# Nine x buffers and an interleaved first norm, split rounding in ternary gate/up, earlier scaled C, weighted x on GpSimd

**Trace summary.** The page is one execution under the profiler, slowest core; times in us unless marked ns, Lnnn a source line. Parts: engine busy times, 40 slices in busy tenths (PEclk is TensorE's granted clock), DMA queues, the critical chain, the costliest instruction groups (busy, mean ns, idle before and its releaser), DMA issues.

```text
span 4521.3 us, 51146 instructions; the slowest of 8 cores (4495.9 to 4521.3 us)
## 1 busy us (share of the span) xinstructions
PE 3923.3 (87%) x17396; PEld 1695.4 (37%) x17396; DVE 2101.4 (46%) x2744; ACT 1232.2 (27%) x1929; POOL 291.6 (6%) x398
## 2 busy tenths in 40 slices
PE   5746999998999999999999779888888885557998
PEld 2313433343444444444444333333333331122443
DVE  2667623534111011011011676666666657669556
ACT  2222212322333343343333111111111113333334
POOL 0121010130000000000000000000000000000000
PEclk8867997799999999999999889999999995789999
DMA  7110331045999999998986028888888880335667
GB/s 148 63 61 21 66 67 28 1 93 132 257 239 236 228 231 223 227 237 220 229 222 182 19 58 144 146 142 147 146 146 144 141 120 33 93 110 150 220 196 237
DMA packets 199116, 656.18 MB, mean 145 GB/s; under 512 B 27160, under 2 KB 27480, under 8 KB 198704
## 3 DMA queue, kind: packets, MB, share of 16 engines
q1 hardware_dynamic: 144848, 488.43, 42.9%
q0 software_dynamic: 43776, 147.70, 18.6%
q10 hardware_dynamic: 10240, 16.79, 2.0%
HBM read 740.40 MB, written 25.17 MB: 169 GB/s over the span
## 4 chain that ended last, share of the span: by engine, by line
PE 53%; DMA 19%; DVE 15%; DVEq 6%; issue 4%; ACT 2%; ACTq 0%; SPq 0%; POOL 0%; POOLq 0%
PE pb L462 17%; DMA wt<-fgT 14%; PE pb L474 10%; PE pb L703 6%; PE pb L508 5%; DMA wu<-wuT 3%; PE pb L553 2%; PE pb L878 2%; DVEq L1186 2%; DVE zrun L1155 2%; DVE tqu L1111 2%; DVEq L1109 2%; DVE tqg L1111 2%; DVE td L1201 1%; PE pb L679 1%
## 5 line engine op out<-in xcount | busy, mean ns | idle before, releaser
L607 PE MATMUL pb<-xq,tqu 128*128 128x512 bf16 x2048 | 465.1, 380 | 92.5 <-DVE tqu L1111 92.3
L508 PE MATMUL pb<-z,td 128*128 128x512 bf16 x2048 | 491.6, 395 | 13.1 <-DVE tmp L1215 8.6
L607 PE MATMUL pb<-xq,tqg 128*128 128x512 bf16 x2048 | 467.5, 382 | 32.6 <-DVE utmp L1137 17.0
L462 PE MATMUL pb<-rms,wg 128*128 128x512 bf16 x2048 | 471.0, 384 | 24.9 <-DMA wu<-wuT 18.4
L462 PE MATMUL pb<-rms,wu 128*128 128x512 bf16 x2048 | 462.9, 379 | 0.0
L919 DVE TENSOR_TENSOR g<-stile,pb 128x512 bf16<-128x512 bf16 x128 | 88.1, 688 | 803.2 <-ACT stile L1460 803.2
L1510 ACT ACTIVATE p0w<-p0w 128x1024 f32<-128x1024 f32 x384 | 401.7, 1049 | 204.8 <-DMA p0w<-fgT 105.5
L474 PE MATMUL pb<-g,wd 128*128 128x512 bf16 x2048 | 445.0, 379 | 0.0
L607 PEld LDWEIGHTS pb<-xq,tqu 128*128 128x128 bf16 x2048 | 196.7, 98 | 349.9 <-issue 123.3
L1537 ACT ACTIVATE stile<-utmp 128x512 bf16<-128x512 f32 x128 | 80.6, 630 | 887.2 <-DVE utmp L1137 887.2
L607 PEld LDWEIGHTS pb<-xq,tqg 128*128 128x128 bf16 x2048 | 197.6, 98 | 290.7 <-issue 64.6
(11 more groups left out here) (238 smaller groups left out, 4039.7 us busy)
## 6 DMA issues: line engine op xcount, KB each, us to landing
fdw<-fdT SPq DMA_DIRECT2D x192, 512.0 KB, 4.5
p0w<-fgT SPq DMA_DIRECT2D x128, 512.0 KB, 18.0
p0w<-fuT SPq DMA_DIRECT2D x128, 512.0 KB, 9.7
p0w<-fdT SPq DMA_DIRECT2D x128, 512.0 KB, 9.1
wt<-fgT SPq DMA_DIRECT2D x128, 512.0 KB, 8.1
wt<-fuT SPq DMA_DIRECT2D x128, 512.0 KB, 8.1
wg<-wgT POOLq DMA_DIRECT2D x64, 512.0 KB, 6.5
wu<-wuT POOLq DMA_DIRECT2D x64, 512.0 KB, 10.8
```

The costliest lines, as they stand in the source:

```text
L462: i = e.matmul(pb[p + 4 * ni][:, 0:512], b[f"{w}{m % 2}"][:, j * 128:(j + 1) * 128], b["rms2"][:, j * T + n0:j * T + n0 + 512], start=(j = ...
L508: i = e.matmul(pb[4 + g % 2][:, 0:512], b["td"][:, p * 1024 + (j % 8) * 128:p * 1024 + (j % 8) * 128 + 128], b["z8"][:, j * T + n * 512:j ...
L607: i = e.matmul(pb[wi + 2 * ni][:, 0:512], b[f"{tq}{m % 2}"][:, j * 128:(j + 1) * 128], b["xq"][:, j * T + n0:j * T + n0 + 512], start=(j = ...
```

**Timings so far.**

| | us |
|---|---|
| median of 3 runs | 4530.72 |
| lowest of the 3 | 4521.16 |
| the profiled execution | 4522.81 |
| its span on the slowest core | 4521.3 |

**Computes.**

```python
x = x + attn(layernorm(x))     # "mixer", then an MLP of its own
x = x + ffn(layernorm(x))      # ternary MLP with Hadamard rotations

# attn(u): 
h = rmsnorm(u)
z, xBC, dt = split(h @ in_proj.T)          # 2048 + 3072 + 32 columns
x, B, C = split(silu(causal_conv4(xBC)))   # 512, 512, 2048
dt = softplus(dt + dt_bias);  dA = exp(-dt * exp(A_log))
state = state * dA + dt * x * B;  y = state . C    # over the tokens, 32 heads
h = u + rmsnorm((y + D * x) * silu(z)) @ out_proj.T
return h + (silu(n @ gate.T) * (n @ up.T)) @ down.T     # n = rmsnorm(h)

# ffn(u): bitlinear(silu(bitlinear(u, g)) * bitlinear(u, u_), d), with
def bitlinear(x, w):
    xq = quantize each token of hadamard(x) to 8 bits by its absolute maximum
    s = mean(abs(w));  wq = clip(round(w / s), -1, 1) * s
    return xq @ wq.T
```

**Patch.**

- The mixer has nine buffers for x instead of five; the resident weights load after the first x. `XT` says which buffer each of the 16 pieces of x uses.
- Sums for the halves of the own tokens are made between in-projection groups; each normed piece of VectorE alternates with convolutions, rows or weighted x.
- Scaled C is made two pieces per z group among the first z groups, instead of one per z group, each half on its own 32 partitions; the last two z groups are made inside the start of the scan.
- The weighted x of the scan is made on GpSimd instead of VectorE.
- In ternary gate/up, ScalarE computes w/s plus a large constant that rounds; VectorE subtracts it and clips, in two operations; there are four weight buffers, and Silu is written in place. The stores of the rotated result (`z8` from `stg`) are issued by GpSimd instead of ScalarE.

```diff
+    ("xt5", 132, 128, 2048, F32), ("xt6", 140, 128, 2048, F32),
+    ("xt7", 164, 128, 2048, F32), ("xt8", 172, 128, 2048, F32),
...
-    ("wt2", 185, 128, 1024, F32), ("sgn6", 189, 128, 1024, BF16),
-    ("stile6", 191, 128, 512, BF16), ("utmp", 193, 128, 512, F32),
+    ("wt2", 185, 128, 1024, F32), ("wt3", 189, 128, 1024, F32),
...
-          + [("dt" if k < 0 else "xb", k, 1, n) for k in range(-1, 8) for n in range(2)]
+          + [("dt" if k < 0 else "xb", k, 1, n) for n in range(2) for k in range(-1, 3)]
+          + [("xb", k, 1, n) for k in range(3, 8) for n in range(2)]
...
+XT = (0, 1, 2, 3, 4, 5, 6, 7, 0, 1, 2, 3, 4, 7, 8, 0)
+XLD = [XT[:q].count(XT[q]) + 1 for q in range(16)]
...
-            if i >= 3:
-                e.wait_ge(s("q_w"), i - 2)
-            e.dma_start(out=b[f"wt{i % 3}"], in_=h["fgT" if q < 2 else "fuT"][m, :, (q % 2) * 1024:(q % 2 + 1) * 1024]).then_inc(s(f"wt_ld{i % 3}"), 16)
+            if i == 3:
+                e.wait_ge(s("p5_nrm"), 32)
+            if i >= 4:
+                e.wait_ge(s("q_w"), i - 3)
+            e.dma_start(out=b[f"wt{i % 4}"], in_=h["fgT" if q < 2 else "fuT"][m, :, (q % 2) * 1024:(q % 2 + 1) * 1024]).then_inc(s(f"tw_ld{i % 4}"), 16)
...
+            if 8 <= q < 13:
+                e.wait_ge(s("x_nrm"), 4 * (q - 8) + 4)
+            elif q == 13:
+                e.wait_ge(s("x_nrm"), 32)
+            elif q == 15:
+                e.wait_ge(s("x_nrm"), 36)
+                for i in range(4):
...
+        e.wait_ge(s("in_ld3"), 16)
         e.dma_start(out=b["wdt"].rearrange("p (j c) -> p j c", j=16),
-                    in_=h["winT"][40].rearrange("p (j c) -> p j c", j=16)[:, :, 0:32]).then_inc(s("wres_ld"), 16)
+                    in_=h["winT"][40].rearrange("p (j c) -> p j c", j=16)[:, :, 0:32]).then_inc(s("wres_a"), 16)
         for k in range(8):
-            e.dma_start(out=b["wres"][:, k * 2048:(k + 1) * 2048], in_=h["winT"][16 + k]).then_inc(s("wres_ld"), 16)
-        for k in range(4):
-            self.gpsimd_ring(e, k)
+            e.dma_start(out=b["wres"][:, k * 2048:(k + 1) * 2048], in_=h["winT"][16 + k]).then_inc(s("wres_a" if k < 3 else "wres_b"), 16)
...
+        for i in range(NCH - 1):
+            e.wait_ge(s("xt_cp"), 9 + i)
+            if i >= 2:
+                e.wait_ge(s("sc_st"), 2 * (i - 1))
+            self.weighted(e, f"xtb{i % 2}", i, f"wxt{i % 2}").then_inc(s("sc_wx"), 1)
...
-        self.tensor_sums(e, 0)
-        self.tensor_sums(e, 1)
-        e.wait_ge(s("wres_ld"), 16 * 9)
-        self.tensor_groups(e, 0, 9)
-        self.tensor_sums(e, 2)
-        self.tensor_groups(e, 9, 18)
-        self.tensor_sums(e, 3)
+        self.tensor_sums(e, 0, 0, 16)
+        self.tensor_sums(e, 1, 0, 16)
+        e.wait_ge(s("wres_a"), 64)
+        for g in range(18):
+            if g == 4:
+                e.wait_ge(s("wres_b"), 80)
+            self.tensor_groups(e, g, g + 1)
+            if g % 9 < 8:
+                self.tensor_sums(e, 2 + g // 9, 2 * (g % 9), 2 * (g % 9) + 2)
...
+            if i % 2:
+                self.tensor_groups(e, 18 + i // 2, 19 + i // 2)
...
-        for k in range(32):
+        for k in range(30):
             if k:
                 self.tensor_groups(e, zg + k, zg + k + 1)
-            self.tensor_cscale(e, k)
+            if 4 <= k < 20:
+                self.tensor_cscale(e, 2 * k - 8)
+                self.tensor_cscale(e, 2 * k - 7)
...
+        r0 = 32 + 32 * n
+        e.matmul(self.pb[3 + n][:, 0:512],
+                 b["selblk"][r0:r0 + 32, blk * 128:(blk + 1) * 128], b["expL"][r0:r0 + 32, 512 * n:512 * n + 512], start=True, stop=True).then_inc(s("cs_mm"), 1)
...
+        self.tensor_groups(e, last - 2, last - 1)
         self.tensor_bc(e, 0)
+        self.tensor_groups(e, last - 1, last)
...
-        wt = b[f"wt{i % 3}"]
         if m >= 2 and q == 0:
             e.wait_ge(s("t_u"), 2 * (m - 1))
-        e.wait_ge(s(f"wt_ld{i % 3}"), 16 * (i // 3 + 1))
-        e.tensor_scalar(b["sgn6"], wt, b["abc3"][:, 3 + wi:4 + wi], None, OP.is_lt)
-        e.drain()
-        tq = b[("tqg" if wi == 0 else "tqu") + str(m % 2)]
-        e.scalar_tensor_tensor(tq[:, hf * 1024:(hf + 1) * 1024], wt, b["abc3"][:, wi:wi + 1],
-                               b["sgn6"], OP.is_gt, OP.subtract).then_inc(s("q_w"), 1)
-        e.drain()
+        e.wait_ge(s("q_r"), i + 1)
+        w, tq = b[f"wt{i % 4}"], b[("tqg" if wi == 0 else "tqu") + str(m % 2)]
+        e.tensor_scalar(w, w, MAGIC, -1.0, OP.subtract, OP.max)
+        e.drain()
+        e.tensor_single_scalar(tq[:, hf * 1024:(hf + 1) * 1024], w, 1.0, OP.min).then_inc(s("q_w"), 1)
 
     def vector_gu6(self, e):
 
@@ -1119,21 +1164,22 @@
                 self.vector_up(e, m - 1, 1)
             if m + 1 < 64:
                 self.vector_quant6(e, 4 * m + 4)
-                self.vector_quant6(e, 4 * m + 5)
             self.vector_gate(e, m, 0)
             if m + 1 < 64:
-                self.vector_quant6(e, 4 * m + 6)
+                self.vector_quant6(e, 4 * m + 5)
             self.vector_up(e, m, 0)
             if m + 1 < 64:
+                self.vector_quant6(e, 4 * m + 6)
+            self.vector_gate(e, m, 1)
+            if m + 1 < 64:
                 self.vector_quant6(e, 4 * m + 7)
-            self.vector_gate(e, m, 1)
...
-            if g == 0 and i < 7:
-                e.wait_ge(s("xt_cp"), 9 + i)
-                if i >= 2:
-                    e.wait_ge(s("sc_st"), 2 * (i - 1))
-                self.vector_wx(e, f"xtb{i % 2}", i, f"wxt{i % 2}").then_inc(s("sc_wx"), 1)
...
+        for m in range(16):
+            self.vector_normed(e, 0, m)
...
+            self.vector_normed(e, 2, m)
+            if m == 3:
+                self.vector_rows(e, 0)
+            if m == 9:
+                self.vector_rowsw(e, 0)
+            if m % 2:
+                self.vector_conv(e, 8 + m // 2)
...
+            if u == 18:
+                self.vector_rows(e, 1)
+            if u == 20:
+                self.vector_rowsw(e, 1)
...
+    def scalar_round6(self, e, i):
+
+        b, s = self.b, self.s
+        w = b[f"wt{i % 4}"]
+        wi = i % 4 // 2
+        if i == 0:
+            e.wait_ge(s("abc_rd"), 1)
+        e.wait_ge(s(f"tw_ld{i % 4}"), 16 * (i // 4 + 1))
+        e.activation(w, w, AF.Identity, bias=b["magic"][:, 0:1], scale=b["abc3"][:, 12 + wi:13 + wi]).then_inc(s("q_r"), 1)
...
-        e.activation(b["stile6"], b["utmp"], AF.Silu).then_inc(s("g_silu"), 1)
+        e.activation(b["utmp"], b["utmp"], AF.Silu).then_inc(s("g_silu"), 1)
...
+            if hn and g % 9 < 8:
+                self.scalar_squares(e, hn, 2 * (g % 9), 2 * (g % 9) + 2)
...
+        e.wait_ge(s("h2_st"), 256)
+        for m in range(64):
+            e.wait_ge(s("h128_ev"), 2 * m + 2)
+            for par in range(2):
+                e.dma_start(out=b["z8"][64 * par + m:64 * par + m + 1, :].rearrange("p (j t) -> p j t", j=64),
+                            in_=b[f"stg{m % 2}"][par:128:2, :]).then_inc(s(f"z_st{m % 2}"), 16)
```

More of the change, by code:

```diff
@@ L282, in sync_mixer @@
             hn, mq = divmod(q, 4)
[L283 to L284 removed]
+            if 8 <= q < 13:
[5 more added lines that the diff above has]
+                for i in range(4):
                     self.sync_ln_store(e, i)
[L286 to L289, removed]
             src = h["xprevT" if hn < 2 else "xT"][mq * 512:(mq + 1) * 512, 3 + 512 * (hn % 2):515 + 512 * (hn % 2)]
[L291 to L293 removed]
+            e.dma_start(out=b[f"xt{XT[q]}"].rearrange("p (k t) -> p k t", k=4),
+                        in_=src.rearrange("(k p) t -> p k t", p=128)).then_inc(s(f"in_ld{XT[q]}"), 16)
+        for i in range(4, 32):
             self.sync_ln_store(e, i)
@@ L298, in sync_mixer @@
         e.wait_ge(s("ln_rd"), 32)
-        e.dma_start(out=b["selblk"][32:64, :], in_=h["selblk"]).then_inc(s("selb_ld"), 16)
+        for k in (32, 64):
+            e.dma_start(out=b["selblk"][k:k + 32, :], in_=h["selblk"]).then_inc(s("selb_ld"), 16)
         for i in range(NCH):
@@ L387, in gpsimd_mixer @@
             q = 8 + i // 4
-            e.tensor_tensor(b[f"lnt{i % 2}"], b[f"xt{q % 5}"][:, (m % 4) * 512:(m % 4 + 1) * 512], b["rr"],
+            e.tensor_tensor(b[f"lnt{i % 2}"], b[f"xt{XT[q]}"][:, (m % 4) * 512:(m % 4 + 1) * 512], b["rr"],
                             OP.mult).then_inc(s("ln_rd"), 1)
+        e.wait_ge(s("ln_rd"), 32)
+        e.wait_ge(s("x_nrm"), 64)
+        for k in range(4):
+            self.gpsimd_ring(e, k)
         e.wait_ge(s("rw_L"), 2)
@@ L658, in tensor_mixer, with tensor_sums @@
         e.wait_ge(s("P_cp"), 1)
-        for k in range(32):
+        for k in range(30):
             if k:
                 self.tensor_groups(e, zg + k, zg + k + 1)
-            self.tensor_cscale(e, k)
+            if 4 <= k < 20:
+                self.tensor_cscale(e, 2 * k - 8)
+                self.tensor_cscale(e, 2 * k - 7)
         self.tensor_scan(e)
         self.tensor_outproj(e)
-    def tensor_sums(self, e, hn):
```

(140 more changed lines are left out.)

52 lines of the change are left out of this document (27 added, 25 removed).

**Predicted.** Neither changed stage was taken to be at a hard limit: TensorE waited for loads or alternated with VectorE. 105 + 65 + 20 + 15 = 205 us off 4530.7 gave 4325 us, 4245 to 4420 in 8 of 10 cases.

**Effect.** The kernel now needs 5.6% less time.

The changed kernel takes 4289.89 us (median of 4 runs, 4288.15 to 4295.09) against 4530.72 us before (median of 3, 4521.16 to 4581.73): the ratio of the means is 0.9442, with a 95% interval of 0.9357 to 0.9526.

The account below looks back on a forecast made before the run.

Parts of the forecast that it names:

- A fourth buffer lets the load start a quarter earlier; 105 of 127 us come back.: Ternary gate/up: TensorE gets its next block's weights in time, returning about 105 of its 127 idle us.
- the rest staying as waits for loads, because the DMA engines are already 85% busy: Ternary gate/up: what remains of the 127 idle us after about 105 return was to stay as load waits.
- VectorE's shorter pair of operations as a part of that gain.: Ternary gate/up: VectorE's 748 + 1284 ns per quarter become two operations near 748 ns, with rounding on ScalarE.
- The strongest way to the other side: the DMA engines at 0.85 are the true limit.: Ternary gate/up: fourth buffer only lengthens loads; interleaved mixer returns only 40 us; about 4490 us, no separate chance given.
- Interleaving makes VectorE the limit of the front: 65 us.: Mixer's front, 170 to 405 us: interleaving TensorE and VectorE work cuts 235 us to about 170, 65 us less.
- The nine x buffers: 20 us, an estimate without a row.: Mixer's front: the second half of x loads before the first is normed, 20 us.
- Weighted x, scaled C and the deferred z groups: 15 us together.: Mixer: the scan's weighted x, scaled C and the deferred z groups were put at 15 us together.
- its three terms: Mixer: interleaving 65 us, nine x buffers 20 us, and weighted x, scaled C and deferred z groups 15 us.
- both halves: The sum's two parts: ternary gate/up at 105 us, and the mixer at 65 + 20 + 15 us.

**Why the prediction was right, and where its sizes were off.**

The main cause of the outcome is two waits that were taken off the path, and both were shown by taking them back. The larger is the load wait of ternary gate/up: with the fourth weight buffer alone, in the kernel before, the stage fell from 1063.0 to 933.4 us from first to last product, as far as the whole change brought it (933.5); with only that buffer taken out of the changed kernel it went back up to 1075.1 us, and the kernel from 4289.89 to 4422.76 us. The other is the mixer's front, which had TensorE and VectorE work in turns: put back in sequence it cost 66.1 us at the start of the scan and 59 us of the kernel's time, and with five x buffers 48.5 and 35 us.

- *A fourth buffer lets the load start a quarter earlier; 105 of 127 us come back.* Right in mechanism, 25 us short in size: 129.5 us came back. The forecast reads a wait of some 11 us per block out of a load that took 11.65 us on the chain; VectorE's own waits for these loads were 218.6 us over 61 quarters, 3.6 us each. The step that was mis-sized is "the rest staying as waits for loads, because the DMA engines are already 85% busy". A busy share is no capacity: at 0.86 they moved 162 GB/s instead of 140, and the waits for loads in the stage came to 0.5 us.
- *VectorE's shorter pair of operations as a part of that gain.* This did not hold. With the comparisons back on VectorE (661 us busy instead of 499) the stage stayed at 933.5 us. The rounding on ScalarE earned 0.8 us, ahead of the stage (53.9 us instead of 54.7 from the first quantized activation to the first product).
- *The strongest way to the other side: the DMA engines at 0.85 are the true limit.* It fell with the same numbers, 164 GB/s at 0.87 with the buffer alone.
- *Interleaving makes VectorE the limit of the front: 65 us.* Right: from 180 to 302 us VectorE is busy 114.83 of 122 us, and the sequence put back moved the start of the scan by 66.1 us.
- *The nine x buffers: 20 us, an estimate without a row.* Too small. Taken out of the interleaved kernel they cost 48.5 us at the start of the scan, since TensorE's first group starts 13.3 us later, and its sums now stand between groups and wait 37.6 us for the own tokens' x. Forecast as separate terms, the two are in part one: undone singly, interleaving, buffers and scaled C sum to 128.4 us (66.1 + 48.5 + 13.8), where all together the start of the scan moved 121.0.
- *Weighted x, scaled C and the deferred z groups: 15 us together.* Scaled C on separate partitions alone is 13.8 us. For the weighted x no gain is to be seen: in 157 us of the scan before TensorE was busy 153.12, and in 165 us after 162.99, so VectorE's products of 2.28 us can't have held it up by more than 3.9 us in all. It was not tried alone. The z groups' deferral was not tried either.
- *What was not forecast: the scan.* Of the 121.0 us at the start of the scan 109.7 are left at its end: from first to last product of the scores it ran 201.8 us instead of 190.5. About 3 us of this is the z group that is now made behind the first scores (TensorE takes up their first product 5.0 us after VectorE began it, instead of 1.9). The rest goes with TensorE's clock, as the windows below show: with the granted clock at 0.50 for about 106 us the same scan takes 188.9 us, with about 140 us it takes 201.8. So the mixer's 109.7 us come near the 100 us of its three terms in part by luck: undone singly the parts come to 128.4 us, and what they share (7.4 us) and the longer scan (11.3 us) took that down.
- *What was not forecast: ternary down.* With what leads to it, it took 12.5 us more. Of these, 5.6 us come between ternary gate/up's last product and VectorE's first quarter of ternary down: 99.1 to 99.4 us on every core of the two kernels in which ScalarE issues the stores of the rotated result (the kernel before, and the same with the fourth buffer), 104.7 to 105.0 us on every core of the six runs in which GpSimd issues them. The chain names the reason, before and after (start us, us, what):

```profile
3719.75 10.18 DMA z<-stg
```

```profile
3473.53 15.36 POOLq L232
```

Before, the last store itself was waited for; after, all engines wait at the stage's barrier for GpSimd's drain behind its stores (L232). The stores were not put back on ScalarE alone. The other 6.9 us lie in the products of ternary down, 631.4 us from first to last start before and 638.2 after; there the eight cores differ by as much, 630.5 to 636.8 before and 631.4 to 640.7 after.

The sum was thus 205 us forecast and 241 us measured between the medians, with both halves too small and the losses in the scan and in ternary down missing.

**What to carry to other kernels.**

When the chain of waits alternates one load and the work that frees its buffer, count how long ahead of its use each load is issued and add buffers until that exceeds the landing time; making the work faster does not help while the landing time is the larger part. Check before adding a term for a faster engine whether the engine that sets the pace waits for it at all. Work that is interleaved in an in-order list hands its own waits to everything behind it, so its inputs must be early first. A store moved to another engine's list is not free either: that engine's drain then stands in front of the next barrier.

**What the runs showed of the hardware that was not expected.**

**A busy share of the DMA engines is not a rate.** In ternary gate/up they were busy 0.79 moving 141 GB/s (the changed kernel with three buffers), 0.85 moving 140 (before), 0.86 moving 162 (after) and 0.92 moving 163 (comparisons back on VectorE); in ternary down after (3943 to 4286 us) they moved 212 GB/s at a share of 0.68.

**Matmuls of 32 rows on different partitions run side by side.** Four took 1.13 us on two sets of partitions, 1.98 us on one. The Trainium skill says so in "TensorEngine Tiling (Array Packing)", Key Properties: tiles work independently and are tied to their partitions; the trace agrees: on two sets the four take 0.57 of the time that they take on one.

**VectorE slows down beside GpSimd.** The timeline of the kernel after, in the mixer's front:

```profile
259.77 3.35 DVE L1433 TENSOR_TENSOR wxp<-xtp,wT 128x2048 bf16<-128x2048 bf16 x1
...
261.51 2.74 POOL L405 TENSOR_TENSOR lnt<-xt,rr 128x512 f32<-128x512 f32 x1 [0.53 <-DMA scln<-lnt]
263.05 1.75 DVE L1368 TENSOR_TENSOR xt<-xt,mean 128x512 f32<-128x512 f32 x1
...
264.72 0.74 DVE L1359 SCALAR_TENSOR_TENSOR rm<-xt,c_wln,rrho 128x512 bf16<-128x512 f32 x1
265.00 1.58 POOL L405 TENSOR_TENSOR lnt<-xt,rr 128x512 f32<-128x512 f32 x1 [0.76 <-DVE xt L1368]
265.38 1.75 DVE L1368 TENSOR_TENSOR xt<-xt,mean 128x512 f32<-128x512 f32 x1
```

While GpSimd multiplies `lnt`, VectorE's weighted x takes 3.35 us and its subtraction 1.75 us. In the run with the front in sequence, where the weighted x begins after GpSimd's last `lnt`, all eight took 2.29 us; after the change they sum to 24.1 us instead of 18.3. So interleaving pays 5.8 us of its gain back here. The subtraction, whose shortest is 0.68 us, slows beside `lnt` in both orders. The Trainium skill's "GPSIMD Engine Reference", 1. Specifications, says that GpSimd shares its SBUF interfaces with VectorE, with contention for VectorE's instructions with two SBUF inputs; both of these have two, and the trace agrees.

**The scan's clock.** Windows of 20 us of the kernel after, core 6:

```profile
740.00:760.00 20.00, 20.00 (x77) 6.57 (x75) 6.90 (x17) 5.51 (x9) 3.62 (x1) 0.52 0.00 1
760.00:780.00 20.00, 19.28 (x135) 7.99 (x134) 11.53 (x28) 8.61 (x14) 6.60 (x3) 1.00 0.01 1
```

With TensorE busy almost all the time, the granted clock stands at 0.50 (1.2 GHz) from about 619 us and returns to 1.00 (2.4 GHz) near 759 us, after some 140 us. It differs from core to core in one execution: on core 4 it returns at 720 us, after 106 us, and the scan there takes 188.9 us instead of 201.8. Five of the eight cores have the long stretch, two the short one, and one lies between (195.0 us). With five x buffers and with the front in sequence all eight cores have the short stretch and a scan of 188.8 or 188.9 us. The six cores with more than 106 us had already dipped to 0.50 for some us before the scan (core 6: 0.75 in the mean from 606 to 612 us), the two others had not. What decides when the clock returns no run here shows.
